# A two-layer transformer on one core: the second layer's norm moved to ScalarE, rotated halves copied by ScalarE, part of its projections done beside the routing

## What was changed

- Second attention: the layer norm moves from two VectorE instructions at the end of a step to two ScalarE activations after group 8 of the next step (lag 5). GpSimd computes a shift, -mean * rstd, for them. `DEPTH` becomes 6.
- The halves of q and k exchanged for the rotation are no longer loaded by two more transfers: ScalarE copies them after group 15.
- 15 of the 32 fronts are computed within the routing block (and again after the experts, should those run). The others are computed ahead of the pipeline, none inside step 2. The last four groups of stores are issued in step 2, once the stacks of batch 0 have landed, and the exponentials of step 3 wait for them one by one.
- First attention: the norm of a batch stands at the start of the next step instead of the end, without its wait for the second half of the maxima; several places in `AT` shift by one or two groups.

```diff
-      "attn1": dict(act_mT1=1, act_oT=(4, 5), act_onT=13, act_mT0=9,
-                    dve_o=9, dve_split0=7, dve_split1=15, dve_v=5, dve_y=15, dve_var=15, dve_ln=15,
-                    pe_mT1=2, pe_oT=7, pe_v=4, pe_onT=11, pe_mT0=9, pe_y=15,
-                    pe_pv={2: [(4, 2), (4, 3)], 9: [(3, 0), (3, 1)]})}
+      "attn1": dict(act_mT1=0, act_oT=(2, 4), act_onT=13, act_mT0=10, act_v=None, act_half=15, act_ln=8, dve_o=9,
+                    dve_split0=7, dve_split1=15, dve_v=5, dve_y=15, dve_var=15, dve_ln=None, pe_mT1=2, pe_oT=7,
+                    pe_v=6, pe_onT=11, pe_mT0=10, pe_y=15, pe_pv={9: [(3, 0), (3, 1)], 2: [(4, 2), (4, 3)]},
+                    give={"rest": [0], "lo": [0], "ln": [0]}, ln_lag=5, ln_on="act")}
+HALF_ON = "act"
-DEPTH = 5
+DEPTH = 6
+FRONT_MOE = 15
+STORED = ((3, 7), (7, 11), (11, 15), (15, 19), (19, 23), (23, 27), (27, 31), (31, 32))
+STORED_MOE, STORED_LATE = 3, 4
...
+            def finish_norm(st):                                   # GpSimd, at the start of a step
...
+                if ln_on == "act":
+                    pool.wait_ge(rstd_kept, st.seq(LN, c=1))
+                    nc.gpsimd.tensor_tensor(shift[:, :], rstd[:, :], mv[:, :, 0], ALU.mult).then_inc(product_kept, 1)
+                    pool.wait_ge(product_kept, st.seq(LN, c=1))
+                    apart(pool, mem)
+                    nc.gpsimd.tensor_scalar(shift[:, :], shift[:, :], -1.0, 0.0, ALU.mult, ALU.add)\
+                        .then_inc(shift_kept, 1)
...
             def step(st):                                          # ScalarE
                 for n in range(H):
-                    if fronted and not st.loop and st.off == 2 and FRONT_EARLY + n < B:
-                        front(FRONT_EARLY + n)
+                    if fronted and not st.loop and st.off == 2 and n < PROBS:
+                        if n == 0:
+                            act.wait_ge(q_stacked[0], 16 * STACKS)
+                            act.wait_ge(k_stacked[0], 16 * STACKS)
+                        store_front(STORED_LATE + n)
...
                             if fronted and not st.loop and st.off == 3:
-                                for stored in front_stored:
-                                    act.wait_ge(stored, 16)
+                                act.wait_ge(front_stored[STORED_LATE + u], 16)
...
+                    if fronted and HALF_ON == "act" and n == at["act_half"] and st.has(-1) and \
+                            (st.loop or st.off >= SLOTS - 1):
+                        sl = st.slot(-1)
+                        act.wait_ge(qk_loaded[sl], st.turn(-1, 16 * QK_LOADS, -16 * QK_LOADS))
+                        for to, of_row in ((0, P // 2), (P // 2, 0)):
+                            nc.scalar.copy(q_half[to:to + P // 2, sl, :, :].rearrange("p s n -> p (s n)"),
+                                           qk[of_row:of_row + P // 2, sl, :, :].rearrange("p s n -> p (s n)"))\
+                                .then_inc(half_kept, 1)
+                    if ln_on == "act" and n == at["act_ln"] and st.has(LN):
+                        act.wait_ge(shift_kept, st.seq(LN, c=1))
+                        for t in range(TB):
+                            tile = x_all[:, bass.ds(st.seq(LN, TB, t), 1), :].rearrange("p t c -> p (t c)")
+                            nc.scalar.activation(tile, y_sb[:, t, :], ACT.Identity, bias=shift[:, t:t + 1],
+                                                 scale=rstd[:, t:t + 1]).then_inc(ln_kept, 1)
...
             if fronted:
-                for b in range(FRONT_EARLY):
+                for b in range(FRONT_MOE, B):
                     front(b)
...
                 groups(step)                                       # routing block, ScalarE
-                weigh(1)
+                for b in range(FRONT_MOE):
+                    if b == WEIGH_BEFORE:
+                        weigh(1)
+                    act.wait_ge(front_ready, b + 1)
+                    keep_qk(b, front_kept)
+                    n = group_ending(b)
+                    if n is not None:
+                        act.wait_ge(front_kept, kept_by(b))
+                        store(act, n, front_stored[n])
```

More of the change, by code:

```diff
@@ L32, with kept_by, group_ending @@
 SLOTS = 3
[L34 to L37, removed]
-      "attn1": dict(act_mT1=1, act_oT=(4, 5), act_onT=13, act_mT0=9,
-                    dve_o=9, dve_split0=7, dve_split1=15, dve_v=5, dve_y=15, dve_var=15, dve_ln=15,
-                    pe_mT1=2, pe_oT=7, pe_v=4, pe_onT=11, pe_mT0=9, pe_y=15,
-                    pe_pv={2: [(4, 2), (4, 3)], 9: [(3, 0), (3, 1)]})}
+AT = {"attn0": dict(act_mT1=2, act_qk=(3, 3), act_oT=(3, 5), act_onT=8, act_mT0=10, act_v=None, dve_o=7,
+                    dve_split0=7, dve_split1=15, dve_v=5, dve_y=12, dve_var=15, dve_ln=None, pe_mT1=2, pe_qk=0,
+                    pe_oT=7, pe_v=5, pe_onT=8, pe_mT0=10, pe_y=12,
+                    pe_pv={8: [(3, 0), (3, 1)], 14: [(3, 2)], 3: [(4, 3)]}, give={"rest": [0], "turn": [0]},
+                    ln_lag=5, ln_on="pool"),
+      "attn1": dict(act_mT1=0, act_oT=(2, 4), act_onT=13, act_mT0=10, act_v=None, act_half=15, act_ln=8, dve_o=9,
[3 more added lines that the diff above has]
+HALF_ON = "act"
 PROBS = 4
-LN_ON_POOL = ("attn0",)
-DEPTH = 5
+DEPTH = 6
+LAST_FIXED = 4
 X_CHUNKS = ((0, 2), (2, 8), (8, 20), (20, 32))
 X_FRONTS = {-1: range(0, 1), 0: range(1, 3), 1: range(3, 13), 2: range(13, B // 2)}
-FRONT_GROUP = 4
-FRONT_EARLY = 20
+FRONT_MOE = 15
+STORED = ((3, 7), (7, 11), (11, 15), (15, 19), (19, 23), (23, 27), (27, 31), (31, 32))
+STORED_MOE, STORED_LATE = 3, 4
+def kept_by(b):
+    return 3 * (b + 1) if b < SLOTS else 2 * SLOTS + b + 1
+def group_ending(b):
+    for n, (_, to) in enumerate(STORED):
+        if b + 1 == to:
+            return n
+    return None
 def strided(ap, dims):
@@ L149, in attention @@
         square = sb("square", [P, TB])
+        shift = sb("shift", [P, TB])
         if lora:
@@ L162, in attention @@
         xT_loaded = [sem(f"xT_loaded{j}") for j in range(SLOTS)]
-        front_ready, front_kept = sem("front_ready"), sem("front_kept")
+        half_kept = sem("half_kept")
         if fronted:
             qk_loaded = [sem(f"qk_loaded{j}") for j in range(SLOTS)]
-            front_stored = [sem(f"front_stored{n}") for n in range(-(-(B - SLOTS) // FRONT_GROUP))]
+            front_ready, front_kept, front_stored = (mem[k] for k in ("front_ready", "front_kept", "front_stored"))
+        else:
+            front_ready, front_kept = sem("front_ready"), sem("front_kept")
         parts_stored = [sem(f"parts_stored{j}") for j in range(SLOTS)]
@@ L192, in attention @@
         UNITS, ROW_BANKS = NH * TB, 3
[L194 to L199, removed]
+        QK_LOADS = 3 if HALF_ON == "dma" else 1
         def fronts_for(st):
-            return B // 2 if st.off == DEPTH - 1 else st.off // 2 + 1
+            return B // 2 if st.off == LAST_FIXED else st.off // 2 + 1
         def staged(b):
-            n = (b - SLOTS) % (4 * PROBS)
-            return probs[:, n // 4, n % 4, :]
+            return probs[:, (b - SLOTS) // 4 % PROBS, (b - SLOTS) % 4, :]
         def probs_of(st, lag, u):
@@ L232, in load_qk @@
                     for n, (first, _) in enumerate(STORED):
-                        if st.off == DEPTH - 1 or first == st.off + 1:
+                        if st.off == LAST_FIXED or first == st.off + 1:
                             sp.wait_ge(front_stored[n], 16)
@@ L237, in load_qk @@
                 sp.dma_start(qk[:, sl, :, :].rearrange("p s n -> p (s n)"), of).then_inc(qk_loaded[sl], 16)
-                for to, of_row in ((0, P // 2), (P // 2, 0)):
+                for to, of_row in ((0, P // 2), (P // 2, 0)) if HALF_ON == "dma" else ():
                     sp.dma_start(q_half[to:to + P // 2, sl, :, :].rearrange("p s n -> p (s n)"),
@@ L285, in _, with give_way @@
         def _(pool):
+            def give_way(st, op):
+                for g in at["give"].get(op, ()):
+                    if st.has(2):
+                        pool.wait_ge(mparts_kept, st.seq(2, 2, g + 1))
+            def finish_norm(st):
+                pool.wait_ge(mv_kept, st.seq(LN, TB, TB))
+                apart(pool, mem)
+                nc.gpsimd.tensor_scalar(var[:, :], mv[:, :, 1], EPS, 0.0, ALU.add, ALU.add).then_inc(var_kept, 1)
+                pool.wait_ge(var_kept, st.seq(LN, c=1))
+                if ln_on == "act":
+                    wait(pool, ln_kept, st.seq(LN, TB))
+                nc.gpsimd.tensor_tensor(rstd[:, :], var[:, :], mem["minus_half"][:, 0:TB], ALU.pow)\
+                    .then_inc(rstd_kept, 1)
+                if ln_on == "act":
+                    pool.wait_ge(rstd_kept, st.seq(LN, c=1))
+                    nc.gpsimd.tensor_tensor(shift[:, :], rstd[:, :], mv[:, :, 0], ALU.mult).then_inc(product_kept, 1)
+                    pool.wait_ge(product_kept, st.seq(LN, c=1))
+                    apart(pool, mem)
```

(142 more changed lines are left out.)

23 lines of the change are left out of this document (14 added, 9 removed).

## What the kernel has to compute

```python
x = _layernorm(x + _L0_attn_ref(x, w_qkv, b_qkv, a_q, b_q, a_v, b_v, w_proj, b_proj))  # LoRA on q and v
x = _layernorm(x + _L0_ffn_ref(x, gate_w, w1, b1, w2, b2))                             # 8 experts, top 2
x = _layernorm(x + _L1_attn_ref(x, w_qkv, w_proj))                                     # rotary, causal
x = _layernorm(x + _L1_ffn_ref(x, ...))                                                # 64 spline tiles

# _L0_ffn_ref: an expert chosen by more tokens than cap drops all of them
cap = int(CAPACITY_FACTOR * N / E);  keep = counts <= cap;  valid = keep[a_e]
# _L1_attn_ref
q = q * cos + _rotate_half(q) * sin
k = k * cos + _rotate_half(k) * sin
att = softmax(where(causal, q @ k.T * scale, min));  y = att @ v;  return y @ w_proj
```

## The kernel as it stood

| stretch, us | what runs | PE | DVE | ACT | POOL | clock |
|---|---|---|---|---|---|---|
| 140 to 280 | first attention | 97% | 85% | 72% | 55% | 1.00 |
| 560 to 580 | routing | 31% | 82% | 27% | 0% | 0.75 |
| 580 to 600 | fronts | 79% | 2% | 62% | 55% | 0.83 |
| 600 to 620 | fronts, first scores | 62% | 9% | 32% | 39% | 0.83 |
| 720 to 860 | second attention | 86% | 78% | 52% | 49% | 0.95 |
| 860 to 1000 | second attention | 87% | 77% | 51% | 47% | 0.93 |
| 1220 to 1409 | spline block | 18% | 83% | 40% | 38% | 0.51 |

### Its profile

How to read it: one execution, slowest core, us unless ns; L and a number is a source line. 1 busy time by engine, 2 the same in 40 slices (tenths; PEclk the granted TensorE clock), 3 DMA queues, 4 the chain that set the end, 5 groups by cost and what they waited for, 6 DMA issues and landing times. The chain is left out here.

```text
span 1408.9 us, 36010 instructions
## 1 busy us (share of the span) xinstructions
PE 1096.9 (78%) x11349; PEld 803.1 (57%) x11349; DVE 1035.9 (74%) x2676; ACT 778.3 (55%) x1727; POOL 626.9 (44%) x845
## 2 busy tenths in 40 slices
PE   4799999999999996478888888888888897701330
PEld 3466666666666654356776777777777784401220
DVE  3688888888888871435877777777777772598886
ACT  2376776776776774335555555545555464500675
POOL 3245555555555532343544444444444414100666
PEclk9799999999999998798999999989999898855555
DMA  7545445445445410196656666655666521100012
GB/s 194 140 117 129 122 115 129 119 117 129 119 118 130 120 46 2 40 290 165 144 134 141 140 142 142 140 125 132 142 139 140 133 52 53 67 0 1 21 40 60
DMA packets 124967, 155.98 MB, mean 111 GB/s; under 512 B 13506, under 2 KB 100962, under 8 KB 115682
## 3 DMA queue, kind: packets, MB, share of 16 engines
q1 hardware_dynamic: 118114, 147.25, 42.8%
q10 hardware_dynamic: 6784, 7.86, 1.7%
HBM read 96.04 MB, written 45.35 MB: 100 GB/s over the span
## 5 line engine op out<-in xcount | busy, mean ns | idle before, releaser
L475 DVE TENSOR_REDUCE attn_negmax<-attn_row_ps 128x2 f32<-128x512 f32 (+1 forms) x1024 | 599.6, 618 | 202.5 <-PE attn_row_ps L665 190.6
L419 ACT ACTIVATE attn_probs<-attn_col_ps 128x512 f32<-128x512 f32 (+1 forms) x1024 | 532.9, 542 | 239.9 <-PE attn_col_ps L687 227.6
L687 PE MATMUL attn_col_ps<-q_st,k_st 74*128 74x256 bf16 (+1 forms) x2048 | 375.3, 265 | 16.4 <-ACT attn_probs L419 14.3
L665 PE MATMUL attn_row_ps<-k_st,q_st 72*128 72x256 bf16 (+1 forms) x2048 | 376.5, 266 | 8.8 <-DMA k_st<-attn_scratch 7.8
L687 PEld LDWEIGHTS attn_col_ps<-q_st,k_st 74*128 74x128 bf16 x2048 | 184.4, 100 | 99.5 <-ACT attn_probs L419 48.0
L704 PE MATMUL attn_out_ps<-attn_probs,v_sb 128*32 128x256 f32 (+1 forms) x4096 | 228.8, 356 | 0.7 <-ACT attn_probs L419 0.7
L665 PEld LDWEIGHTS attn_row_ps<-k_st,q_st 72*128 72x128 bf16 x2048 | 204.7, 100 | 36.6 <-issue 8.8
L661 PE MATMUL attn_row_ps<-mask_qk,ident_h 128*128 128x256 bf16 x512 | 147.3, 288 | 67.3 <-DVE attn_negmax L475 59.8
L704 PEld LDWEIGHTS attn_out_ps<-attn_probs,v_sb 128*32 128x32 f32 x4096 | 122.3, 110 | 71.1 <-issue 20.2
L325 POOL TENSOR_TENSOR attn_rest<-attn_qk,attn_parts 128x512 f32<-128x512 f32 x64 | 74.1, 1158 | 188.1 <-DVE attn_mparts L488 187.8
L683 PE MATMUL attn_col_ps<-mask_kq,ident_h 128*128 128x256 bf16 x512 | 147.3, 288 | 9.2 <-ACT attn_probs L419 5.1
(11 more groups left out here) (232 smaller groups left out, 1668.8 us busy)
## 6 DMA issues: line engine op xcount, KB each, us to landing
q_st<-attn_scratch SPq DMA_DIRECT2D x192, 192.0 KB
k_st<-attn_scratch SPq DMA_DIRECT2D x192, 192.0 KB
attn_scratch<-attn_parts SPq DMA_DIRECT2D x64, 384.0 KB, 2.8
attn_scratch<-attn_parts SPq DMA_DIRECT2D x64, 128.0 KB, 2.8
attn_qk<-attn_qk_scratch SPq DMA_DIRECT2D x29, 256.0 KB, 7.6
attn_q_half<-attn_qk_scratch SPq DMA_DIRECT2D x58, 128.0 KB, 7.7
attn_qk_scratch<-attn_probs ACTq DMA_DIRECT2D x7, 1024.0 KB, 9.3
attn_xT<-x_mid SPq DMA_DIRECT2D x32, 128.0 KB, 2.4
```

Source lines behind the costliest of these rows:

```text
L419: nc.scalar.activation(probs_of(st, 3, u)[:, j, 0:W], col_ps[:, n % 2, 0:W], ACT.Exp, scale=scale).then_inc(probs_kept, 1)
L475: nc.vector.tensor_reduce(negmax[:, t, 2 * p:2 * p + 2], row_ps[:, row_bank(st, u), 0:2 * keys].rearrange("p (a k) -> p a k", a=2), AX_X, ...
L665: last = nc.tensor.matmul(bank[:, a * keys:(a + 1) * keys], q_st[0:KROWS, sl, h, t * P:(t + 1) * P], k_st[0:KROWS, sl, h, 0:keys], start=n ...
L687: last = nc.tensor.matmul(bank[:, t * N:(t + 1) * N - first], k_st[0:rows, sl, h, t * P:(t + 1) * P], q_st[0:rows, sl, h, first:N], start= ...
```

## On the chip

New time over old: 0.9231, so faster.

The changed kernel takes 1306.47 us (median, 1304.86 to 1307.53), the kernel before beside it 1415.44 us: a ratio of 0.9231 (95% interval 0.9212 to 0.9251), 109 us less.

The account below looks back on a forecast made before the run. TensorE was taken as the second attention's limit, interrupted by VectorE once a step. From 1414.6 us, 54 us for that loop and 14 us between the layers were subtracted, giving 1347 us, range 1322 to 1378 us.

Parts of the forecast that it names:

- the first attention: First attention: TensorE 97% busy and GpSimd's order of work hardly changed, so zero gain, give or take 5 us.
- the second attention: Loop of the second attention: the step becomes 15.7 us instead of 17.4 us, and the loop gains 54 us.
- The norm at the end of a step of the second attention: Second attention, step's end: VectorE's wait and norm stop TensorE 2.3 us a step; removing them gains nearly all of 73 us.
- ScalarE's added work: Second attention: copied halves (1.18 us a step) and norm on ScalarE delay TensorE by 0.6 us a step, 19 us.
- The norm on ScalarE: Second attention: the norm costs ScalarE 0.5 us a step, estimated from its other copies.
- Between the layers: Between the two attentions: the first exponentials of step 3 come 14 us earlier relative to the rest.
- the fronts moved ahead: Between the layers: fifteen fronts fill ScalarE's idle gap from 566 to 583 us; the first rotation starts 2 to 3 us earlier.
- the stores held back: Before the second attention's scores: the first stacks no longer share the transfers with most of the stores; part of the 14 us.
- the spline block: Spline block: untouched by the change, with no term in the sum.

## Looking back

### Why the prediction was wrong

The kernel took 1306.47 us, where 1347 us were forecast. The direction and the main mechanism were right. Two terms of the sum were not: the first attention, put at nothing, gained 25.4 us, and the second attention, put at 54 us, gained 69.5 us. The main cause of the measured gain is that the norm no longer stands at the end of a step of the second attention. Term by term:

- **The norm at the end of a step of the second attention: right in kind, its price too low.** The prediction said that VectorE, waiting 1.2 us and then busy for 2 x 1.29 us, stops TensorE for 2.3 us a step, 73 us in all. With that norm alone put back at the end of the step the changed kernel took 1376.63 us, 70 us more, and the step 17.30 us in place of 14.65 us. The term that was mis-sized is what one stop costs. It counted the standing time only. Behind the stop, the granted clock fell from 1.00 to 0.50 (2.4 to 1.2 GHz) for some 3 us in 14 of the 26 steps of the loop before. Its steps take 16.2 us at clock 1.00, 17.8 to 17.9 us at 0.90, and a few 19.3 us at 0.82. The mean is 17.21 us, so the lowered clock adds (17.21 - 16.2) x 26 = 26 us, an estimate, of delay that no row of waits lists. In the loop of the changed kernel, which has no such stop, the clock is 1.00 throughout. The Trainium skill, page "TensorE: Matmul & The Clock Gate", Part 1, says that the gate is set by how busy the engine has been recently; the trace agrees: in one such step the clock was full up to the stop of 2.26 us and half of that after it.
- **ScalarE's added work: the stop right, the net effect on the wrong side.** The prediction took 0.6 us a step from TensorE for the copied halves; the stop measured 0.47 us. It priced the copies as pure loss and the two transfers that they replace as nothing. With these transfers back the kernel took 1324.13 us, 18 us more: the 8 KB transfer of the maxima, issued no later, lands later beside their traffic, and TensorE waits 1.2 us a step for it. The kernel before, with the same two transfers but a step of 17.21 us, had only 3.2 us of such waits from 640 to 1140 us. The copies alone would not have paid: with the norm alone back at the end of the step, and the halves still copied by ScalarE, the step is 17.30 us. The norm on ScalarE, put at 0.5 us, takes 0.87 us and costs no stop. The norm and the copies together: forecast 1.7 us less per step, measured 17.21 - 14.65 = 2.56 us. The other shifted places of the second attention were not tested by themselves.
- **The first attention, "zero, give or take 5 us": the step that failed outright.** It gained 25.4 us. The prediction read 97% busy as a limit and looked only at the moved norm. The shifted places mattered: with the first attention's old places alone the kernel took 1334.07 us and the step 15.15 us in place of 14.31 us; with its old place of the norm alone 1305.6 us, no change. A busy share of 97% leaves 0.45 us of 15.15 us. The stop of 0.40 us at the exponentials, which the old places cause and the new ones don't, is nearly all of that; the step got shorter by 0.84 us, so the rest came out of time that the profile counts as busy. The ends of matmuls are modelled in it, and where this rest lay was not taken apart.
- **Between the layers: right in size.** 14 us were forecast, 12.6 us came: the first exponential stands 14.7 us earlier after entry into the second attention, and the routing takes 2.0 us longer. Two reasons were given, the fronts moved ahead and the stores held back. With the last four groups of stores issued early the time was 1307.49 us, no difference, so holding them back is worth nothing measurable. That leaves the moved fronts, which were not put back by themselves.

The sum, in the two profiled executions: 69.5 + 25.4 + 12.6 - 1.7 (the spline block) = 105.8 us, where 54 + 0 + 14 = 68 us was forecast.

Partly open: how the stop divides between the wait for the reciprocal deviation and the long pair of instructions. With the norm on VectorE but a step later, after group 4, the kernel took 1309.06 us, so neither VectorE as such nor its share of busy time was the trouble; but there the wait was gone and the pair took 1.6 us, both at once. The last steps of the run with the norm back at the end of the step point to the length of the pair: with the wait still at 1.25 us and a pair of 0.60 us, TensorE stood for 0.34 us and the step was 0.5 us longer than in the changed kernel, where in the loop, with a pair of 2.5 us, it stood for 1.6 us and the step was 2.65 us longer. No run changed the length alone.

### What to carry to other kernels

Price a stop of TensorE at its length plus the clock behind it: look at the granted clock step by step, and where long and short steps alternate, compare the two. A task that stops the pace-setting engine may need only a later moment and not another engine: after group 4 of the next step the norm could stay on VectorE (1309.06 us against 1306.47 us). And before a shift of small tasks by one group is called neutral, look at what each waits for at its place and which work stands behind it; a busy share near 100% doesn't rule out a gain.

### What the runs showed of the hardware

- The two TENSOR_SCALAR of the norm (128x128 f32 in SBUF, each) took 1283 to 1300 ns apiece in all 34 cases of 720 to 1000 us, where GpSimd's rotation ran beside them with operations of 1.26 us. In the last steps, without a rotation, an instruction took 341 to 349 ns and the pair 0.60 us. The Trainium skill, page "SBUF — State Buffer", section "SBUF: two separate sides", says that VectorE in a two-port mode and GpSimd take a shared pair of ports exclusively, for a whole instruction. The traces agree: each long instruction takes about as long as one GpSimd operation, and the pair put after group 4 ended 0.34 us after the GpSimd operation it met.
- ScalarE's activation of 128x128 f32 with scale and bias took 483 ns, and the pair 0.87 us, where a copy of 128x256 from PSUM, one instruction for the same number of elements, took 0.37 us. The two differ in operation and memory as well as in width.
